# One expert of eight computed for all tokens instead of gathered and scattered, in a one-core attention and mixture-of-experts layer

## The chip, the cores and the metric

The kernel runs on one core of a Trainium2 chip. The metric is the device time of one execution in microseconds (us); less is better. A core has five engines that work side by side, each with its own queue of instructions in program order: PE (TensorE, matrix products), DVE (VectorE), ACT (ScalarE), POOL (GpSimd, which here also issues the indirect DMAs) and SP (SyncE, which here only issues DMAs). They wait for one another through semaphores.

## What is computed

A layer on 16 x 256 = 4096 tokens of width 128, all in float32: attention with 16 heads, a residual and a layer norm, and then a mixture of eight experts in which each expert chooses its tokens, again with a residual and a layer norm. The second half is the one that matters here (x is what the first layer norm left):

```python
n = b * l; k = n * 2 // 8                    # 4096 tokens, 1024 for each of 8 experts
xt = x.reshape(n, h)
S = jax.nn.sigmoid(xt @ Wg).T
G, I = jax.lax.top_k(S, k)
ex = xt[I]
hid = gelu(einsum('ekh,ehf->ekf', ex, W1) + b1[:, None, :])      # 128 -> 512
out = (einsum('ekf,efh->ekh', hid, W2) + b2[:, None, :]) * G[..., None]   # 512 -> 128
new_x = zeros_like(xt).at[I.reshape(-1)].add(out.reshape(-1, h))
x = layernorm(x + new_x)
```

An expert therefore works on 1024 of the 4096 tokens, and a token may be taken by several experts or by none.

## The kernel before

The core runs one hand-written program for each engine; nothing reorders it. The attention takes the first 340 us or so. Then the rows of x, normalised, lie in SBUF as `rows` (128 partitions x 32 tiles x 136: 128 values and eight gates of a token; token number = 128 x tile + partition). SP stores them twice in DRAM: into `summed` (128 values, line 340), to which the experts' results are added later, and into `x1_table` (with the gates, line 342), from which the rows are gathered.

A search on DVE and PE finds each expert's threshold, and one-hot matrices (DVE line 1104, scaled by token numbers on POOL line 486 or ACT line 607, multiplied on PE line 831) turn the choice into lists of 1024 token numbers, `index`. This is done in two groups: experts 0 and 1, then experts 2 to 7 (`GROUPS`, `BLOCKS`). The semaphore `found` counts the finished groups; the products of the experts wait for its value 2.

The expert stage works in 16 blocks, two of 512 tokens for each expert:

- POOL gathers the rows of a block with four indirect DMAs of 128 tokens each (`gather`, line 497).
- PE transposes them (`turn`, line 818), DVE copies the result out (`copy_turned`, line 1131).
- PE multiplies by the first weights (`up`, line 858: four products of 128x512), ACT applies gelu to each (line 619), PE multiplies by the second weights (`down`, line 873: 16 products of 128x128, in four chunks c). `turn` of block blk + 2 stands before the fourth chunk of `down(blk)`.
- DVE adds the bias (`add_up`, line 1171) and scales each chunk by the gate (line 1179), and POOL adds it to `summed` in DRAM by an indirect DMA with addition (`scatter`, line 507), again four for each block.

Each float32 product is two matmul instructions in the trace, so a block shows as 8 transposes or fewer, 8 matmuls of `up` and 32 of `down`. The order of PE is: `up(blk-1, (2, 3))`, `up(blk, (0, 1))`, `down(blk-1)`. The order of POOL's queue is: gather 0, gather 1, gather 2, half of scatter 0, half of gather 3, the rest of scatter 0, the rest of gather 3, scatter 1, then for each expert e from 4 on gather e and scatter e - 2, and at the end the last two scatters. `gather(e)` waits until both blocks of expert e - 2 are transposed and its gates kept; a scatter waits until the expert before it has landed entirely and until DVE has made its chunk.

When every expert has been scattered, SP reads `summed` back into `xc_all` in four quarters (line 353), DVE takes the statistics of each tile of 128 tokens (lines 1191, 1194), ACT and DVE normalise (lines 625, 1163), and SP stores the output in quarters (line 357). For this last part a partition holds 32 tokens that follow one another in DRAM (`(p t) d -> p t d`), so that a quarter is one run of 4096 bytes for each partition.

Of the kernel before, what the change touches and what calls it, by code (L numbers as in the profile page):

```python
# [5 lines left out]
P = 128  # L6
ALU = mybir.AluOpType
# [27 lines left out]
GROUPS = [(0, 2), (2, 6)]  # L35
# [3 lines left out]
BLOCKS = [[(0, 2)], [(2, 4), (6, 2)]]  # L39
# [52 lines left out]
def post_ln_layer(nc, x, Wq, bq, Wl, bl, Wk, bk, Wv, bv, Wo, bo, Wg, W1, b1, W2, b2, out):  # L92
    with ExitStack() as ctx:
# [139 lines left out]
        y_out = v_ones[:].rearrange("p s j h c -> p (s j h c)").rearrange("p (s k d) -> p s k d", s=2, k=CHUNKS)  # L233
        f_stats, f_mv = stats, sb("f_mv", [P, TILES, 2])
# [21 lines left out]
        SCATTERED = 16 * CHUNKS  # L256

        block = ctx.enter_context(nc.Block())

        def product_of(first, n):  # L260

            at = {0: ps_second[:, 0, 0:64], 2: ps_second[:, 1, 0:128], 6: ps_second[:, 0, 64:128]}[first]
            return at[0:32 * n]
# [20 lines left out]
        summed_rows = summed.rearrange("(p t) d -> p t d", p=P)  # L284
        out_rows = out.rearrange("b s d -> (b s) d").rearrange("(p t) d -> p t d", p=P)
# [7 lines left out]
        def _(sp):  # L293
# [44 lines left out]

            sp.wait_ge(rows_scaled, TILES)
# [4 lines left out]
            for e in range(2, EXPERTS):  # L344
# [17 lines left out]
        def _(pool):  # L362
# [166 lines left out]
        def _(act):  # L529
# [83 lines left out]
            for blk in range(2 * EXPERTS):  # L613
                for f in range(FBLK):
# [23 lines left out]
        def _(pe):  # L638
# [240 lines left out]
            for blk in range(1, 2 * EXPERTS):  # L879
                up(blk - 1, (2, 3))  # L880
                up(blk, (0, 1))
                down(blk - 1)
            up(2 * EXPERTS - 1, (2, 3))
            down(2 * EXPERTS - 1)
# [3 lines left out]
        def _(dve):  # L888
# [293 lines left out]
            for blk in range(2, 2 * EXPERTS + 2):  # L1182
                if blk < 2 * EXPERTS:
                    copy_turned(blk)
                add_up(blk - 2)


            for q in range(4):
                dve.wait_ge(f_in[q], 16)
                for t in range(QT * q, QT * (q + 1)):  # L1190
# [30 lines left out]
```

## Time and profile before

| | us |
|---|---|
| median of 3 runs | 622.97 |
| lowest and highest | 621.88, 624.23 |
| profiled execution, its time | 624.74 |
| its span in the trace | 623.0 |

All times of the trace are in us from the start of the span. A busy share is the time in which an engine executes, which says nothing of whether anybody waits for it. The granted clock is the mean of TensorE's clock in a stretch, as a share of 2.4 GHz: 1.00 is 2.4 GHz and 0.50 is 1.2 GHz. "issue" as the cause of an idle time is a gap in which the engine waited for nothing that the profile shows.

### The profile page before, as it was taken

What the parts mean: (1) busy time and instruction counts of PE and PEld (TensorE: products, weight loads), DVE (VectorE), ACT (ScalarE), POOL (GpSimd) and SP (SyncE); (2) the same over time, 40 slices, a digit from 0 to 9 for tenths busy, and PEclk for the clock granted to TensorE, in tenths of its full rate; (3) what the DMA queues carried; (4) which work ended last, traced back from release to release, by engine and by line L of the source; (5) the groups of instructions that cost most, each with busy time, mean ns of one, the idle gap of its engine ahead of it and who ended that gap; (6) DMA issues with size and microseconds to landing.
All of it is one profiled execution on the core that took longest, in us unless ns stands there. A gap on an engine that the chain in (4) does not pass through costs nothing.

```text
span 623.0 us, 9377 instructions
## 1 busy us (share of the span) xinstructions
PE 453.9 (73%) x3415; PEld 323.1 (52%) x3415; DVE 328.5 (53%) x862; ACT 268.7 (43%) x508; POOL 298.1 (48%) x343
## 2 busy tenths in 40 slices
PE   5537999999899999999996112899987594586000
PEld 2125676776667777677763001457765373465000
DVE  7236586767668676788843888813321131132025
ACT  2202666666566666666664800633331131122006
POOL 5373452727234272721000003678887787887730
PEclk9999999999899999999998555569997897879555
DMA  3556252543615354261020280123453343433353
GB/s 90 133 149 148 92 131 93 125 133 72 186 36 121 104 124 134 66 174 37 3 84 22 67 211 1 31 58 79 79 73 61 61 74 65 60 41 34 30 152 138
DMA packets 50076, 55.62 MB, mean 89 GB/s; under 512 B 14732, under 2 KB 40303, under 8 KB 49135
## 3 DMA queue, kind: packets, MB, share of 16 engines
q0 software_dynamic: 28688, 38.10, 29.1%
q1 hardware_dynamic: 17978, 15.26, 8.3%
q10 hardware_dynamic: 3364, 1.66, 0.9%
q8 instruction: 28, 0.46, 0.3%
q14 instruction: 18, 0.14, 0.1%
HBM read 30.41 MB, written 24.25 MB: 88 GB/s over the span
## 4 chain that ended last, share of the span: by engine, by line
PE 49%; POOL 17%; DMA 12%; DVE 10%; issue 6%; ACT 4%; POOLq 0%; ACTq 0%; DVEq 0%; SPq 0%
PE banks L733 9%; POOL summed L507 9%; PE banks L719 9%; PE banks L705 7%; PE banks L858 5%; PE banks L873 5%; DMA q_stack<-shift_t 4%; DMA q_split<-q_lo 4%; POOL taken L497 4%; DVE hT L1034 3%; PE banks L664 2%; PE banks L669 2%; DVE hT L1104 1%; PE banks L831 1%; PE banks L655 1%
## 5 line engine op out<-in xcount | busy, mean ns | idle before, releaser
L590 ACT ACTIVATE probs<-banks 128x512 f32<-128x512 f32 x256 | 147.1, 603 | 114.0 <-PE banks L719 110.5
L909 DVE TENSOR_REDUCE row_max<-banks 128x2 f32<-128x512 f32 x256 | 167.3, 686 | 40.0 <-PE banks L705 38.2
L705 PE MATMUL banks<-k_stack,q_stack 128*128 128x256 f32 x512 | 120.5, 321 | 15.1 <-DMA q_stack<-q_split 15.1
L719 PE MATMUL banks<-q_stack,k_stack 128*128 128x256 f32 x512 | 108.5, 294 | 7.7 <-DMA q_stack<-shift_t 6.4
L507 POOL DMA_INDIRECT summed<-v_ones,index x64 | 100.4, 1569 | 22.8 <-issue 17.4
L705 PEld LDWEIGHTS banks<-k_stack,q_stack 128*128 128x128 f32 x512 | 81.8, 200 | 24.7 <-issue 19.5
L619 ACT ACTIVATE hT<-banks,b_cols 128x512 f32<-128x512 f32 x64 | 43.9, 687 | 110.8 <-PE banks L858 110.8
L719 PEld LDWEIGHTS banks<-q_stack,k_stack 128*128 128x128 f32 x512 | 79.1, 191 | 16.7 <-ACT probs L590 9.1
L423 POOL DMA_DIRECT2D q_stack<-q_split x64 | 35.0, 553 | 98.8 <-PE banks L719 90.2
L497 POOL DMA_INDIRECT taken<-x_table,index x64 | 64.0, 1000 | 23.5 <-issue 18.9
L733 PE MATMUL banks<-probs,v_ones 128*32 128x256 f32 x1024 | 69.4, 389 | 0.5 <-ACT probs L590 0.5
L873 PEld LDWEIGHTS banks<-w_buf,hT 128*128 128x128 f32 x512 | 64.1, 201 | 8.8 <-issue 7.2
L873 PE MATMUL banks<-w_buf,hT 128*128 128x128 f32 x512 | 65.6, 284 | 0.8 <-ACT hT L619 0.8
L1131 DVE COPY k_hi<-banks 128x512 f32<-128x512 f32 x8 | 5.5, 692 | 74.7 <-PE banks L818 74.7
L486 POOL TENSOR_TENSOR hT<-hT,token_id 128x1024 f16<-128x1024 f16 x2 | 5.6, 2812 | 77.2 <-DVE hT L1104 77.2
L921 DVE TENSOR_SCALAR shift_t<-banks 8x128 fp32r<-8x128 f32 x64 | 17.8, 279 | 46.6 <-PE banks L664 44.6
L733 PEld LDWEIGHTS banks<-probs,v_ones 128*32 128x32 f32 x1024 | 26.9, 110 | 20.5 <-ACT probs L590 0.7
L818 PE MATMUL banks<-ident,taken 128*128 128x128 f32 x64 | 12.7, 333 | 30.2 <-DMA taken<-x_table,index 30.2
L858 PE MATMUL banks<-q_hi,w_buf 128*128 128x512 f32 x64 | 33.7, 653 | 0.0
L858 PE MATMUL banks<-k_hi,w_buf 128*128 128x512 f32 x64 | 32.9, 643 | 0.4 <-DVE index L1123 0.4
L607 ACT ACTIVATE hT<-hT,token_id 128x192 f16<-128x192 f16 x32 | 11.9, 443 | 37.9 <-DVE hT L1104 37.9
L818 PEld LDWEIGHTS banks<-ident,taken 128*128 128x128 f32 x64 | 9.0, 170 | 31.1 <-DMA taken<-x_table,index 31.0
(187 smaller groups left out, 560.1 us busy)
## 6 DMA issues: line engine op xcount, KB each, us to landing
q_stack<-q_split POOLq DMA_DIRECT2D x64, 128.0 KB, 3.1
k_stack<-k_split POOLq DMA_DIRECT2D x7, 1024.0 KB, 7.5
k_split<-k_hi POOLq DMA_DIRECT2D x16, 256.0 KB, 5.7
q_split<-q_hi POOLq DMA_DIRECT2D x16, 256.0 KB, 7.7
w_buf<-in_L_ffn_W SPq DMA_DIRECT2D x16, 256.0 KB, 2.9
x_table<-rows SPq DMA_DIRECT2D x1, 2176.0 KB, 14.6
k_split<-k_lo POOLq DMA_DIRECT2D x8, 256.0 KB, 10.8
q_split<-q_lo POOLq DMA_DIRECT2D x8, 256.0 KB, 10.1
```

Source lines behind the costliest of these rows:

```text
L423: g.dma_start(q_stack[32 * r:32 * r + 32, b % SLOTS, r].bitcast(F32), q_split[b // 2 % 2, r, :, :, :, b % 2].rearrange("t d g i -> (t d) g i")
L497: g.indirect_dma_start(taken[:, side, c], None, x1_table, bass.IndirectOffsetOnAxis(ap=index[:, e, c:c + 1], axis=0)).then_inc(taken_in[2 ...
L507: g.indirect_dma_start(summed, bass.IndirectOffsetOnAxis(ap=index[:, e, c:c + 1], axis=0), y_out[:, e % 2, c], None, compute_op=ALU.add).t ...
L590: s.activation(probs[:, NR * (m % 2) + r], ps_second[:, head % 2], ACT.Exp, scale=SCALE).then_inc(exp_done, 1)
L619: s.activation(hT[:, blk % 2, f], ps_up[:, f], ACT.Gelu, bias=b1_cols[:, col:col + 1]).then_inc(gelu_done, 1)
L705: mm = t_.matmul(ps_first[:, u % 3, i * SEQ:(i + 1) * SEQ], q_stack[:, b % SLOTS, r, gg, i * P:(i + 1) * P], k_stack[:, ring, gg, side], s ...
L719: mm = t_.matmul(ps_second[:, u % 2, j * SEQ:(j + 1) * SEQ], k_stack[:, ring, gg, side, j * P:(j + 1) * P], q_stack[:, b % SLOTS, r, gg], ...
L733: mm = t_.matmul(ps_pv[32 * gg:32 * gg + 32, r // 2], v_ones[:, b % 2, j, head_of(r, gg)], probs[:, NG * (m % 2) + gg, j * SEQ:(j + 1) * SEQ],
L818: mm = t_.transpose(ps_turn[:, c * P:(c + 1) * P], taken[:, e % 2, 4 * hb + c, 0:D], ident[:])
L858: t_.matmul(ps_up[:, f], w1_buf[:, e % 2, f * P:(f + 1) * P], taken_t[blk % 2], start=True, stop=True).then_inc(up_full, 1)
L873: mm = t_.matmul(ps_second[:, blk % 2, c * P:(c + 1) * P], hT[:, blk % 2, f, c * P:(c + 1) * P], w2_buf[:, e % 2, f], start=(f == 0), stop ...
L909: v.tensor_reduce(row_max[:, m % NG, 2 * r:2 * r + 2], ps_first[:, u % 3].rearrange("p (i j) -> p i j", i=2), AX, ALU.max).then_inc(first_ ...
```

## The change

Expert 7 is no longer gathered and scattered. Its feed-forward part is computed for all 4096 tokens, in eight blocks of 512 tokens, directly from `rows` in SBUF, and is multiplied by a gate that is zero for the tokens that expert 7 did not choose (`dense_gate` = gate x selection). The results stay in SBUF in `xc_all`. The other seven experts go on as before, in 14 blocks.

- PE: the blocks of the dense expert are woven into the first ten steps of the loop. They share one bank of PSUM (`dense_bank`) for the transposed rows, each of the four first products, and the second product, one after the other. ACT copies the transposed rows out and applies four gelus for each block; DVE adds the bias and multiplies by the gate (`take_dense`).
- SP loads the two weight matrices of expert 7 before it stores `summed`, and does not load them later.
- The second group of one-hot matrices has five experts instead of six.
- At the end `summed` is read into `acc`, a buffer of its own, and DVE adds it to `xc_all` before the statistics (four additions of 128x1024). The read and the store of the output now go by tiles of 128 tokens: `(t p) d -> p t d`, eight runs of 512 bytes for each partition and quarter.

```diff
-GROUPS = [(0, 2), (2, 6)]
+SPARSE = EXPERTS - 1
+DENSE = SPARSE
+GROUPS = [(0, 2), (2, SPARSE - 2)]
-BLOCKS = [[(0, 2)], [(2, 4), (6, 2)]]
+BLOCKS = [[(0, 2)], [(2, 4), (6, SPARSE - 6)]]
...
+        dense_w1, dense_w2 = v_stage[:].rearrange("p a b -> p (a b)"), xT[:].rearrange("p (c d) -> p c d", c=FBLK)
+        dense_h, dense_x = probs[:, 0:FBLK], probs[:, FBLK]
+        dense_bank = ps_pv.rearrange("p r i -> p (r i)")
+        dense_gate = sb("dense_gate", [P, TILES])
+        acc = q_stack[:, 1].rearrange("p r g i -> p (r g i)").bitcast(F32).rearrange("p (t d) -> p t d", d=D)
...
-        summed_rows = summed.rearrange("(p t) d -> p t d", p=P)
-        out_rows = out.rearrange("b s d -> (b s) d").rearrange("(p t) d -> p t d", p=P)
+        summed_rows = summed.rearrange("(t p) d -> p t d", p=P)
+        out_rows = out.rearrange("b (s p) d -> p (b s) d", p=P)
...
+            sp.wait_ge(v_ready, 2 * BATCHES)
+            sp.dma_start(dense_w1, W1[DENSE]).then_inc(dense_w_in, 16)
+            made(sp, ("v", PAIRS - 1))
+            sp.dma_start(dense_w2, W2[DENSE].rearrange("(c f) h -> f c h", f=P)).then_inc(dense_w_in, 16)
...
-            for e in range(EXPERTS):
+            for e in range(SPARSE):
                 sp.wait_ge(scattered[e], SCATTERED)
             for q in range(4):
-                sp.dma_start(xc_all[:, q * QT:(q + 1) * QT], summed_rows[:, q * QT:(q + 1) * QT]).then_inc(f_in[q], 16)
+                sp.dma_start(acc[:, q * QT:(q + 1) * QT], summed_rows[:, q * QT:(q + 1) * QT]).then_inc(f_in[q], 16)
...
-            for e in range(4, EXPERTS):
+            for e in range(4, SPARSE):
                 gather(e)
                 scatter(e - 2)
-            scatter(EXPERTS - 2)
-            scatter(EXPERTS - 1)
+            scatter(SPARSE - 2)
+            scatter(SPARSE - 1)
...
+            def dense(i):
+                act.wait_ge(dense_turned, i + 1)
+                s.copy(dense_x, dense_bank).then_inc(dense_copied, 1)
+                for f in range(FBLK):
+                    act.wait_ge(dense_up, FBLK * i + f + 1)
+                    if f == 0 and i:
+                        act.wait_ge(dense_down, i)
+                    col = FBLK * DENSE + f
+                    s.activation(dense_h[:, f], dense_bank, ACT.Gelu, bias=b1_cols[:, col:col + 1]).then_inc(dense_gelu, 1)
+            gelu(0, (0, 1))
+            for blk in range(1, SPARSE_BLOCKS + 1):
+                gelu(blk - 1, (2, 3))
+                if blk < SPARSE_BLOCKS:
+                    gelu(blk, (0, 1))
+                if blk <= DENSE_BLOCKS:
+                    dense(blk - 1)
...
                 for c in range(4):
-                    if c == TURN_CHUNK and blk + 2 < 2 * EXPERTS:
+                    if c == TURN_CHUNK and blk + 2 < SPARSE_BLOCKS:
                         turn(blk + 2)
                     for f in range(FBLK):
                         mm = t_.matmul(ps_second[:, blk % 2, c * P:(c + 1) * P], hT[:, blk % 2, f, c * P:(c + 1) * P],
                                        w2_buf[:, e % 2, f], start=(f == 0), stop=(f == FBLK - 1))
-                mm.then_inc(down_full, 1)
+                    if c == 3:
+                        mm.then_inc(down_full, 1)
+                    if c and blk < DENSE_BLOCKS:
+                        dense_first(blk, c - 1)
+            def dense_turn(i):
+                if i == 0:
+                    pe.wait_ge(rows_scaled, TILES)
+                else:
+                    pe.wait_ge(dense_added, i)
+                for c in range(4):
+                    mm = t_.transpose(dense_bank[:, c * P:(c + 1) * P], rows[:, 4 * i + c, 0:D], ident[:])
+                mm.then_inc(dense_turned, 1)
+            def dense_first(i, f):
+                if f == 0:
+                    if i == 0:
+                        pe.wait_ge(dense_w_in, 32)
+                    pe.wait_ge(dense_copied, i + 1)
+                else:
+                    pe.wait_ge(dense_gelu, FBLK * i + f)
+                t_.matmul(dense_bank, dense_w1[:, f * P:(f + 1) * P], dense_x, start=True, stop=True).then_inc(dense_up, 1)
+            def dense_second(i):
+                pe.wait_ge(dense_gelu, FBLK * i + FBLK)
+                for c in range(4):
+                    for f in range(FBLK):
+                        mm = t_.matmul(dense_bank[:, c * P:(c + 1) * P], dense_h[:, f, c * P:(c + 1) * P], dense_w2[:, f],
+                                       start=(f == 0), stop=(f == FBLK - 1))
+                mm.then_inc(dense_down, 1)
...
+            for blk in range(1, SPARSE_BLOCKS + 1):
                 up(blk - 1, (2, 3))
-                up(blk, (0, 1))
+                if 2 <= blk < DENSE_BLOCKS + 2:
+                    dense_first(blk - 2, FBLK - 1)
+                    dense_second(blk - 2)
+                if blk < SPARSE_BLOCKS:
+                    up(blk, (0, 1))
+                if blk <= DENSE_BLOCKS:
+                    dense_turn(blk - 1)
                 down(blk - 1)
...
+            def take_dense(i):
+                these = xc_all[:, 4 * i:4 * i + 4]
+                dve.wait_ge(dense_down, i + 1)
+                v.tensor_tensor(these, dense_bank.rearrange("p (c d) -> p c d", c=4),
+                                b2_all[:, DENSE:DENSE + 1].to_broadcast([P, 4, D]), ALU.add).then_inc(dense_added, 1)
+                dve.wait_ge(dense_added, i + 1)
+                v.tensor_tensor(these, these, dense_gate[:, 4 * i:4 * i + 4].unsqueeze(2).to_broadcast([P, 4, D]),
+                                ALU.mult).then_inc(dense_gated, 1)
+            for blk in range(2, SPARSE_BLOCKS + 2):
+                if 3 <= blk < DENSE_BLOCKS + 3:
+                    take_dense(blk - 3)
+                if blk < SPARSE_BLOCKS:
                     copy_turned(blk)
                 add_up(blk - 2)
...
             for q in range(4):
                 dve.wait_ge(f_in[q], 16)
+                these = slice(QT * q, QT * (q + 1))
+                v.tensor_tensor(xc_all[:, these], xc_all[:, these], acc[:, these], ALU.add).then_inc(acc_added, 1)
+                dve.wait_ge(acc_added, q + 1)
```

## Rows read from the trace of the kernel before

**Rows 1.** The page, busy time, share of the span and instructions of each engine.

```profile
PE 453.9 (73%) x3415; PEld 323.1 (52%) x3415; DVE 328.5 (53%) x862; ACT 268.7 (43%) x508; POOL 298.1 (48%) x343
```

**Rows 2.** Chain that ended last, 355 to 623: start us, us, what.

```profile
467.87 0.94 POOL taken L497
469.12 2.53 DMA taken<-x_table,index
471.69 1.11 PE banks L818 x4
472.81 1.71 PE banks L873 x8
```

**Rows 3.** Timeline of POOL, 410 to 600: start, us, engine, line, what [idle before].

```profile
454.11 1.55 POOL L507 DMA_INDIRECT summed<-v_ones,index  x1 [0.31 <-issue]
...
470.37 0.94 POOL L497 DMA_INDIRECT taken<-x_table,index  x1 [0.30 <-issue]
...
533.14 1.56 POOL L507 DMA_INDIRECT summed<-v_ones,index  x1 [0.30 <-issue]
...
596.94 1.55 POOL L507 DMA_INDIRECT summed<-v_ones,index  x1 [0.30 <-issue]
```

**Rows 4.** Timeline of PE, one block of the expert stage.

```profile
429.40 1.88 PE L858 MATMUL banks<-k_hi,w_buf 128*128 128x512 f32 x4
...
432.84 2.84 PE L873 MATMUL banks<-w_buf,hT 128*128 128x128 f32 x24
435.52 0.60 PE L818 MATMUL banks<-ident,taken 128*128 128x128 f32 x4
435.95 1.06 PE L873 MATMUL banks<-w_buf,hT 128*128 128x128 f32 x8
436.85 1.88 PE L858 MATMUL banks<-q_hi,w_buf 128*128 128x512 f32 x4
```

**Rows 5.** Who waited, PE alone, 410 to 600: us, times, longest.

```profile
PE banks L818 <- DMA taken<-x_table,index: 30.2, 4, 8.6
```

**Rows 6.** Busy time by stretch, then granted clock, DMA share and GB/s.

```profile
409.80:422.10 12.30, 12.29 (x49) 7.62 (x50) 1.32 (x3) 5.30 (x7) 9.41 (x10) 0.76 0.24 57
422.10:466.00 43.90, 43.35 (x253) 31.68 (x251) 13.74 (x38) 16.50 (x24) 35.67 (x28) 1.00 0.46 78
```

**Rows 7.** Timeline, the last two blocks: the handing over between engines.

```profile
567.28 0.69 ACT L619 ACTIVATE hT<-banks,b_cols 128x512 f32<-128x512 f32 x1 [0.17 <-PE banks L858]
...
568.02 3.84 PE L873 MATMUL banks<-w_buf,hT 128*128 128x128 f32 x32 [0.78 <-ACT hT L619]
...
571.89 0.69 DVE L1171 TENSOR_TENSOR kq_full<-banks,b_all 128x512 f32<-128x512 f32 x1 [3.85 <-PE banks L873]
...
572.91 1.62 POOL L507 DMA_INDIRECT summed<-v_ones,index  x1 [0.30 <-DVE v_ones L1179]
```

**Rows 8.** Groups of instructions by shape, 378 to 409: busy us, mean ns.

```profile
L1104 DVE TENSOR_TENSOR probs<-iota,slot_a 128x768 f16<-128x768 f32 x8 | 7.6, 948 | 0.0
...
L1104 DVE TENSOR_TENSOR probs<-iota,slot_a 128x1024 f16<-128x1024 f32 x2 | 2.4, 1215 | 0.0
```

**Rows 9.** Timeline of the end: statistics on DVE, normalising on ACT.

```profile
604.25 1.64 DVE L1191 BATCH_NORM_STATS2 stats<-xc_all 128x6 f32<-128x128 f32 x8 [30.75 <-DMA xc_all<-summed]
...
612.52 1.64 DVE L1191 BATCH_NORM_STATS2 stats<-xc_all 128x6 f32<-128x128 f32 x8
...
615.15 4.72 ACT L625 ACTIVATE xc_all<-xc_all,f_bias,f_rstd 128x128 f32<-128x128 f32 x12
```

**Rows 10.** DMA, GB/s in 40 slices of 353 to 376: stores of short runs.

```profile
GB/s 0 0 0 262 300 304 301 305 303 302 302 305 301 244 314 305 306 313 305 309 304 289 285 286 283 285 283 286 145 0 0 0 0 0 0 0 0 0 0 0
```

**Rows 11.** DMA, GB/s in 40 slices of 598 to 623: the end.

```profile
GB/s 0 16 89 1 0 72 170 262 360 419 413 380 341 420 413 105 0 0 0 0 0 0 0 413 419 7 0 85 400 354 0 0 151 406 282 0 275 406 157 0
```

**Rows 12.** Groups by shape, ACT: the table load before the gelus.

```profile
L619 ACT ACT_TABLE_LOAD x1 | 1.3, 1283 | 6.6 <-PE banks L858 6.6
```

More of the change, by code:

```diff
@@ L233, in post_ln_layer @@
         y_out = v_ones[:].rearrange("p s j h c -> p (s j h c)").rearrange("p (s k d) -> p s k d", s=2, k=CHUNKS)
+        dense_w1, dense_w2 = v_stage[:].rearrange("p a b -> p (a b)"), xT[:].rearrange("p (c d) -> p c d", c=FBLK)
[3 more added lines that the diff above has]
+        acc = q_stack[:, 1].rearrange("p r g i -> p (r g i)").bitcast(F32).rearrange("p (t d) -> p t d", d=D)
+        dense_w_in, dense_turned, dense_copied = sem("dense_w_in"), sem("dense_turned"), sem("dense_copied")
+        dense_up, dense_gelu, dense_down = sem("dense_up"), sem("dense_gelu"), sem("dense_down")
+        dense_added, dense_gated, gate_made = sem("dense_added"), sem("dense_gated"), sem("gate_made")
+        acc_added = sem("acc_added")
         f_stats, f_mv = stats, sb("f_mv", [P, TILES, 2])
@@ L256, in post_ln_layer @@
         SCATTERED = 16 * CHUNKS
+        SPARSE_BLOCKS, DENSE_BLOCKS = 2 * SPARSE, TILES // 4
         block = ctx.enter_context(nc.Block())
@@ L262, in product_of @@
             at = {0: ps_second[:, 0, 0:64], 2: ps_second[:, 1, 0:128], 6: ps_second[:, 0, 64:128]}[first]
-            return at[0:32 * n]
+            return at[0:32 * n, 0:32 * n]
         def bank_of(job):
@@ L342, in _ @@
             sp.dma_start(x1_table.rearrange("(t p) d -> p t d", p=P), rows[:]).then_inc(table_out, 16)
-            for e in range(2, EXPERTS):
+            for e in range(2, SPARSE):
                 sp.wait_ge(up_full, 8 * (e - 1))
@@ L611, in _, with gelu @@
             act.wait_ge(b1_out, 1)
-            for blk in range(2 * EXPERTS):
-                for f in range(FBLK):
+            def gelu(blk, fs):
+                for f in fs:
                     act.wait_ge(up_full, FBLK * blk + f + 1)
@@ L874, in down @@
                                        w2_buf[:, e % 2, f], start=(f == 0), stop=(f == FBLK - 1))
-                mm.then_inc(down_full, 1)
+                    if c == 3:
[25 more added lines that the diff above has]
+                mm.then_inc(dense_down, 1)
             pe.wait_ge(found, 2)
             up(0, (0, 1))
-            for blk in range(1, 2 * EXPERTS):
+            for blk in range(1, SPARSE_BLOCKS + 1):
                 up(blk - 1, (2, 3))
-                up(blk, (0, 1))
+                if 2 <= blk < DENSE_BLOCKS + 2:
[5 more added lines that the diff above has]
+                    dense_turn(blk - 1)
                 down(blk - 1)
-            up(2 * EXPERTS - 1, (2, 3))
-            down(2 * EXPERTS - 1)
         @block.vector
@@ L1180, in add_up @@
                                     None, ALU.mult).then_inc(y_made, 1)
-            for blk in range(2, 2 * EXPERTS + 2):
-                if blk < 2 * EXPERTS:
+            def take_dense(i):
+                these = xc_all[:, 4 * i:4 * i + 4]
+                dve.wait_ge(dense_down, i + 1)
+                if i == 0:
+                    dve.wait_ge(rows_scaled, TILES)
+                v.tensor_tensor(these, dense_bank.rearrange("p (c d) -> p c d", c=4),
[3 more added lines that the diff above has]
+                                ALU.mult).then_inc(dense_gated, 1)
+            dve.wait_ge(gates_made, 1)
+            v.tensor_tensor(dense_gate[:].unsqueeze(2), rows[:, :, D + DENSE:D + DENSE + 1], sel[:, :, DENSE:DENSE + 1],
+                            ALU.mult).then_inc(gate_made, 1)
+            dve.wait_ge(gate_made, 1)
+            for blk in range(2, SPARSE_BLOCKS + 2):
+                if 3 <= blk < DENSE_BLOCKS + 3:
+                    take_dense(blk - 3)
+                if blk < SPARSE_BLOCKS:
                     copy_turned(blk)
                 add_up(blk - 2)
+            dve.wait_ge(dense_gated, DENSE_BLOCKS)
             for q in range(4):
                 dve.wait_ge(f_in[q], 16)
+                these = slice(QT * q, QT * (q + 1))
+                v.tensor_tensor(xc_all[:, these], xc_all[:, these], acc[:, these], ALU.add).then_inc(acc_added, 1)
+                dve.wait_ge(acc_added, q + 1)
                 for t in range(QT * q, QT * (q + 1)):
```

## The prediction, made before the changed kernel was run

> **What bounds the kernel now.** The busy shares come first: PE 73%, POOL 48% of the span [rows 1]. They name no bound of the expert stage, so the chain of waits is read next. In the stage it runs along POOL's queue, and whenever it leaves POOL it goes from a gather over its landing (2.5 us) to PE's transposes, which had been waiting for it [rows 2]. POOL's timeline shows why: the gathers and scatters stand back to back, a gather costs 0.94 + 0.30 = 1.24 us and a scatter 1.55 + 0.31 = 1.86 us [rows 3]. A block (four of each) costs POOL 12.4 us, an expert 24.8. The last scatter starts at 596.94, and from there to the end of the span are 26.06 us that hold landing, read back, norm and store.
>
> PE is the other engine to watch. One block on PE, from one pair of first products to the same place of the next, takes 436.85 - 429.40 = 7.45 us, with no gap [rows 4]: four products of `up` (3.44 us), 16 of `down` (3.57), four transposes (0.44). That is the price at the full clock; from 422 to 466 the granted clock is 1.00, and in the first 12.3 us of the stage 0.76 on the mean [rows 6]. PE stands idle for 30.2 us in the stage, all of it for gathers to land [rows 5]. So POOL is the bound with 12.4 us a block, and PE has 5 us of slack in each.
>
> **The change part by part: what leaves POOL.** Eight gathers and eight scatters: 8 x 1.24 + 8 x 1.86 = 24.8 us. If POOL stayed the bound, its last scatter would start at 572.1.
>
> **What PE gets.** A block of the dense expert has the products of an ordinary block: 7.45 us. Eight are added, two ordinary blocks leave. In the steps in which both are present, one turn of the loop is 14.9 us of PE work for one ordinary block, against POOL's 12.4. There PE becomes the bound, before any wait is counted.
>
> **What PE waits for in such a turn.** The dense block has a single bank of PSUM, so each step on PE waits for ACT or DVE to read the last one. From the rows of the last blocks: ACT's last gelu starts at 567.28 and ends at 567.97, PE starts at 568.02, 0.05 later; ACT starts some 0.2 after the product ends (0.17 idle between gelus that wait for products); DVE starts 0.03 after PE's last product and takes 0.69, and POOL starts 1.02 us after DVE's start [rows 7]. One step product, gelu, next product therefore takes 0.2 + 0.69 + 0.05 = 0.94 us of other work on PE if it is to be hidden. Between the four dense first products stand: a chunk of `down` (0.89): 0.05 us too short; a chunk and the transposes (1.33): hidden; two products `up` (1.72): hidden. Before the second dense product nothing stands: 0.94 us of idle PE, and 0.1 for the weight load that it no longer hides (32 matmuls took 3.84 after the wait in rows 7, 3.73 by the pace of a block). The copy of the transposed rows must end within the transposes and two chunks, 0.44 + 1.78 = 2.2 us; ACT needs 0.89 for the gelu ahead of it, 0.69 and 0.05, so 1.6: hidden. `dense_turn` waits for DVE's addition (0.72), behind 1.72 us of `up`: hidden. ACT and DVE have under 7 and under 5 us of work in a turn. Sum: 14.9 + 1.05 = 15.95 us for each turn.
>
> **When the stage starts.** `up` starts at 409.8 behind the second group of one-hots [rows 6]. That group loses one expert of six. DVE's one-hots of 128x768 take 0.95 us each and become 128x640; from 1215 ns for 1024 columns and 948 for 768 follow about 0.81 [rows 8], so up to 16 x 0.13 = 2.1 us less, if DVE paces the group. PE multiplies at the half clock there and may be the pace; the lower end is nothing. I take 1.2, and 408.6 as the start.
>
> **Where PE is then.** Before, the first `down` ended at 422.1, 12.3 us after the start. The dense transposes, two first products and the short wait in front of its end add 2.2: 408.6 + 14.5 = 423.1. Seven turns later `down` of block 7 ends at 423.1 + 7 x 15.95 = 534.8. DVE has its first chunk ready 1.05 us later: 535.8. POOL is waiting: its work for an expert (24.8 us) is 7 us less than PE's two turns (31.9), and it was starved for as much in each expert before, since gather and scatter alternate in its queue and each waits for PE.
>
> **From there to the last scatter** POOL has the second half of scatter 3, gather 6 and scatters 4, 5, 6. That is the very sequence that before began at 533.14 (second half of scatter 4, gather 7, scatters 5, 6, 7) and had its last scatter at 596.94: 63.8 us [rows 3]. PE is ahead of it by then: its remaining six blocks cost some 7 us each without dense work and end near 584, and the last scatters begin after that. So the last scatter starts at 535.8 + 63.8 = 599.6, 2.7 us later than before. The 24.8 us are gone: PE's turns ate them.
>
> **The end.** 26.06 us as before, and four additions of 128x1024 on DVE. Nothing in the trace adds two such tiles from SBUF; the nearest row is the one-hot of 128x1024, 1215 ns [rows 8]; the lower bound is 0.95, the row of 768 columns, the upper the same row and 0.2 of waiting, 1.4. DVE is in line: the statistics of a quarter follow those of the one before with no gap but DVE's own work (604.25 to 612.52 are three quarters' worth of statistics with their scales), and the last 4.72 us of ACT wait for the last statistics [rows 9]. I take 4 x 1.2 = 4.8 us (3.8 to 5.6).
>
> The read and the stores now have runs of 512 bytes. Such stores ran at 300 to 306 GB/s [rows 10], the present runs of 4096 bytes at 410 to 420 [rows 11]. A quarter is 0.524 MB: 1.75 us against 1.27. Only the first read and the last store are in line: 0.5 us each, 1.0 together (0 to 2.5: no row has a read of such runs of this size; the other quarters land under DVE's 4 us). The Trainium skill, in "DMA: Bandwidth & Descriptors" (Specifications), puts the smallest transfer for line rate at 512 bytes. Line rate here would make this term 0; the two rows speak against it, and I go by them.
>
> **Sum.** 599.6 + 26.06 + 4.8 + 1.0 = 631.5 us of span, 8.5 more than 623.0. The profiled execution took 624.74, 1.77 above the median of 622.97; by the difference the median becomes 622.97 + 8.5 = 631.5.
>
> The dense weights' loads, the gate (one small DVE instruction) and SP's two new waits cost nothing: the attention's values are ready long before `rows` is scaled, and PE needs the weights 60 us later. If that cover were gone, two loads of 256 KB, some 3 us each, would stand ahead of the table.
>
> **The rivals.**
> *POOL stays the bound, and it gets faster.* If a turn of PE fitted in 12.4 us, the last scatter would start at 572.1, and the time would be 572.1 + 31.9 = 604. For it: POOL is the bound today and loses 24.8 us, and PE has 30 us idle. Against: 22 blocks x 7.45 = 164 us of PE against 190 of the old stage look as if they fit, but in the first nine turns they come at 14.9. The result turns at 14.6 us a turn (then the last scatter is 9 us earlier, which pays the end), under PE's bare 14.9; cheaper products or dense work overlapped with less array time would be needed.
> *The waits of the dense block are hidden.* If PE has no idle, seven turns save 7 x 1.05 = 7.3: 624.2, no change. For it: a matmul queue that runs ahead. Against: the bank must be read before it is written.
> *ACT changes tables between copy and gelu.* A load costs 1.28 us [rows 12]. Two in each turn: the copy has 0.6 us of slack, the first gelu 0: 0.7 + 1.3 = 2.0 us in each turn, 7 turns and a first: 631.5 + 15 = 646. No row speaks for or against it: none shows a copy after a gelu. The Trainium skill, in "ScalarE: Activation LUTs" (Table sets: the hidden batching unit), has copy in every set of functions; by it this rival is void.
> *More idle in each turn.* A weight load not hidden at each of the six changes between dense and ordinary work, or waits that add up on ACT: 0.7 us a turn, 637.
>
> **How the numbers follow.** Likeliest, PE's turns of about 16 us: 0.72, with its own range from 628 to 635.5. More idle: 0.10. Tables: 0.05. Hidden waits: 0.08. POOL as bound: 0.05. The bounds of the unknown terms are start -0.9 to +1.2, additions -1.0 to +0.8, runs -1.0 to +1.5, and 0.7 us for each 0.1 us of a turn. The range 626 to 640 leaves out the first rival, the tables and part of the hidden waits. 0.5% is 3.1 us, about what a measurement of this kernel can tell from no change. Faster by more: 0.05. Within: the hidden waits and a corner of the likeliest, 0.09. Slower: 0.86.
>
> **What would show each step.** PE: seven turns of 15.9 us between about 423 and 535, with one idle of about 1 us, ended by ACT, before each dense second product. POOL: idle of some 7 us in each expert, ended by DVE's results, until 536, and none from there but for landings; last scatter at about 599.6. Start of `up` at 408.6. At the end four additions of 1.1 to 1.2 us, and stores at 300 GB/s. The prediction is wrong if a turn is under 15.2 or over 16.7 us, if POOL idles after 540 for PE, if the clock is under 0.95 in the turns, or if DVE's additions find cover.

## The result, and the profile of the changed kernel

The changed kernel took 633.13 us (median of 4 runs, 629.81 to 635.60), the kernel before 622.51 in the runs beside it; the ratio is 1.0142, with a 95% interval of 1.0094 to 1.0190. A second measurement gave 1.0142 again (1.0100 to 1.0184). (The medians alone divide to 1.0171 here and to 1.0120 in the second measurement; both lie within the intervals.) The prediction was 631.5 us, in a range of 626 to 640, that is 8.5 us more: slower, as forecast, and 1.4% are 8.8 us, nearly the forecast size. The profiled execution took 632.36 us, its span is 630.6.

First the page, its row of busy times, which answers to [rows 1]:

```profile
PE 489.6 (78%) x3671; PEld 347.7 (55%) x3671; DVE 335.1 (53%) x869; ACT 286.5 (45%) x540; POOL 276.5 (44%) x327
```

PE has 36 us more work, POOL 22 less. The list of who waited, 405 to 605, shows where the idle time has gone:

```profile
DVE xc_all L1261 <- PE banks L942: 51.3, 8, 6.5
...
POOL summed L524 <- DVE v_ones L1252: 25.0, 8, 7.8
...
POOL taken L514 <- DVE gates L1208: 8.0, 2, 7.7
...
PE banks L942 <- ACT probs L648: 6.2, 8, 0.8
```

In [rows 5] PE waited 30.2 us for gathers. That wait is gone, and POOL now waits 33 us for results of DVE, which has them from PE. What PE itself still waits for are eight times 0.78 us for ACT, ahead of the dense second product.

One turn of the loop on PE with a dense block in it, which answers to [rows 4] (L935 and L942 are the dense first and second products, L924 the dense transposes; each float32 product is two matmuls):

```profile
424.97 3.84 PE L942 MATMUL banks<-xT,probs 128*128 128x128 f32 x32 [0.78 <-ACT probs L648]
428.65 1.88 PE L895 MATMUL banks<-k_hi,w_buf 128*128 128x512 f32 x4
430.37 0.60 PE L924 MATMUL banks<-ident,rows 128*128 128x128 f32 x4
430.81 1.95 PE L910 MATMUL banks<-w_buf,hT 128*128 128x128 f32 x16
432.59 1.02 PE L935 MATMUL banks<-probs,v_stage 128*128 128x512 f32 x2
433.45 1.05 PE L910 MATMUL banks<-w_buf,hT 128*128 128x128 f32 x8
434.39 1.12 PE L935 MATMUL banks<-probs,v_stage 128*128 128x512 f32 x2
435.36 0.60 PE L855 MATMUL banks<-ident,taken 128*128 128x128 f32 x4
435.79 1.06 PE L910 MATMUL banks<-w_buf,hT 128*128 128x128 f32 x8
436.69 1.02 PE L935 MATMUL banks<-probs,v_stage 128*128 128x512 f32 x2
437.55 1.88 PE L895 MATMUL banks<-k_hi,w_buf 128*128 128x512 f32 x4
439.26 1.02 PE L935 MATMUL banks<-probs,v_stage 128*128 128x512 f32 x2
441.06 3.84 PE L942 MATMUL banks<-xT,probs 128*128 128x128 f32 x32 [0.78 <-ACT probs L648]
...
537.60 3.84 PE L942 MATMUL banks<-xT,probs 128*128 128x128 f32 x32 [0.78 <-ACT probs L648]
```

From one dense second product to the next are 441.06 - 424.97 = 16.09 us, and the seven turns to 537.60 are 16.09 each. The profile shows no other wait in a turn. The granted clock from 421 to 537 is 1.00.

POOL's timeline, the places where it waits for something other than its own issue, answers to [rows 3]:

```profile
437.56 1.01 POOL L514 DMA_INDIRECT taken<-x_table,index  x1 [7.72 <-DVE gates L1208]
...
470.36 1.55 POOL L524 DMA_INDIRECT summed<-v_ones,index  x1 [7.79 <-DVE v_ones L1252]
...
502.53 1.55 POOL L524 DMA_INDIRECT summed<-v_ones,index  x1 [7.36 <-DVE v_ones L1252]
...
534.71 1.55 POOL L524 DMA_INDIRECT summed<-v_ones,index  x1 [7.36 <-DVE v_ones L1252]
...
598.79 1.56 POOL L524 DMA_INDIRECT summed<-v_ones,index  x1 [0.30 <-issue]
```

Once in each expert POOL stands for 7.4 to 7.8 us. From 534.71 on it is the bound again, and its last scatter starts 64.08 us later, where the kernel before took 63.80 for the same sequence [rows 3].

The end, a timeline that answers to [rows 9]:

```profile
602.14 3.89 SPq L370 DMA_DIRECT2D q_stack<-summed  x4
606.32 1.23 DVE L1283 TENSOR_TENSOR xc_all<-xc_all,q_stack 128x1024 f32<-128x1024 f32 x1 [21.84 <-DMA q_stack<-summed]
...
609.81 1.19 DVE L1283 TENSOR_TENSOR xc_all<-xc_all,q_stack 128x1024 f32<-128x1024 f32 x1
611.04 1.64 DVE L1286 BATCH_NORM_STATS2 stats<-xc_all 128x6 f32<-128x128 f32 x8
...
622.26 4.72 ACT L662 ACTIVATE xc_all<-xc_all,f_bias,f_rstd 128x128 f32<-128x128 f32 x12
```

The additions stand in DVE's line. The read and the stores run at 283 to 292 GB/s, in the same 40-slice view as [rows 11]:

```profile
GB/s 0 76 9 0 110 224 348 313 289 292 289 291 290 254 7 0 0 0 0 0 0 3 283 290 100 0 0 131 290 255 0 0 0 268 289 120 274 291 112 0
```

The span can be cut at three marks that both kernels have: the first one-hot on DVE, the first `up` on PE, the last scatter on POOL. This row of the changed kernel's timeline is the first mark:

```profile
378.30 1.23 DVE L1177 TENSOR_TENSOR hT<-iota,slot_b 128x1024 f16<-128x1024 f32 x1
```

| part, us | before | after | difference | predicted |
|---|---|---|---|---|
| start to first one-hot | 379.62 | 378.30 | -1.3 | 0 |
| to first `up` | 30.19 | 27.69 | -2.5 | -1.2 |
| to last scatter | 187.13 | 192.80 | +5.7 | +3.9 |
| to the end | 26.06 | 31.81 | +5.8 | +5.8 |
| span | 623.0 | 630.6 | +7.6 | +8.5 |

The first part holds nothing of the change but SP's two loads of dense weights, issued at 322.12 and 322.67. In the twelve profiled executions of this study it lies between 377.2 and 382.4 us, with one exception named below; the two without these loads took 379.6 and 382.4, so they cost nothing that shows. The experiments are therefore compared by the time from the first one-hot to the end: 243.4 us for the kernel before, 252.3 for the changed one. Each of these times is of one profiled execution. The ratios beside them are of whole runs.

One thing in the compared part varies by itself. The first `up`s begin at the lower clock, and how soon it rises differs: their first eight matmuls took 6.74 us in the changed kernel and between 5.10 and 6.76 in the other profiles. Where PE is the bound, a difference there is a difference of the whole; it is named where it matters.

### The profile page after: what moved, and what is told of

Same layout as the page of the kernel before. It is cut to its first block, busy times and chain, and to the rows that moved or that the text cites. A ratio compares the mean times of both kernels' runs of the same rounds, so it can differ in the third digit from the quotient of the medians.

```text
span 630.6 us, 9910 instructions
## 1 busy us (share of the span) xinstructions
PE 489.6 (78%) x3671; PEld 347.7 (55%) x3671; DVE 335.1 (53%) x869; ACT 286.5 (45%) x540; POOL 276.5 (44%) x327
## 4 chain that ended last, share of the span: by engine, by line
PE 63%; DMA 14%; DVE 11%; ACT 5%; POOL 3%; issue 3%; POOLq 0%; ACTq 0%; DVEq 0%; SPq 0%
DMA q_stack<-shift_t 9%; PE banks L770 8%; PE banks L756 8%; PE banks L895 8%; PE banks L910 7%; PE banks L742 7%; PE banks L942 5%; PE banks L935 5%; DVE hT L1107 2%; DMA q_split<-q_lo 2%; POOL summed L524 2%; PE banks L701 2%; PE banks L706 1%; DVE hT L1177 1%; PE banks L692 1%
## 5 line engine op out<-in xcount | busy, mean ns | idle before, releaser
L524 POOL DMA_INDIRECT summed<-v_ones,index x56 | 87.9, 1569 | 43.1 <-DVE v_ones L1252 25.0
L514 POOL DMA_INDIRECT taken<-x_table,index x56 | 55.0, 983 | 28.0 <-issue 14.9
L637 ACT ACTIVATE hT<-banks,b_cols 128x512 f32<-128x512 f32 x56 | 37.4, 686 | 54.9 <-PE banks L895 54.9
L910 PEld LDWEIGHTS banks<-w_buf,hT 128*128 128x128 f32 x448 | 53.7, 192 | 7.8 <-issue 6.2
L910 PE MATMUL banks<-w_buf,hT 128*128 128x128 f32 x448 | 55.7, 275 | 0.8 <-ACT hT L637 0.8
L648 ACT ACTIVATE probs<-banks,b_cols 128x512 f32<-128x512 f32 x32 | 22.0, 687 | 52.2 <-PE banks L935 52.2
L942 PEld LDWEIGHTS banks<-xT,probs 128*128 128x128 f32 x256 | 29.2, 192 | 12.8 <-ACT probs L648 12.8
L942 PE MATMUL banks<-xT,probs 128*128 128x128 f32 x256 | 30.7, 278 | 6.2 <-ACT probs L648 6.2
L935 PE MATMUL banks<-probs,v_stage 128*128 128x512 f32 x64 | 33.6, 606 | 0.0
L1261 DVE TENSOR_TENSOR xc_all<-banks,b_all 128x512 f32<-128x512 f32 x8 | 5.5, 691 | 51.3 <-PE banks L942 51.3
## 6 DMA issues: line engine op xcount, KB each, us to landing
x_table<-rows SPq DMA_DIRECT2D x1, 2176.0 KB, 14.6
```

Of the source, the lines that this page charges most:

```text
L514: g.indirect_dma_start(taken[:, side, c], None, x1_table, bass.IndirectOffsetOnAxis(ap=index[:, e, c:c + 1], axis=0)).then_inc(taken_in[2 ...
L524: g.indirect_dma_start(summed, bass.IndirectOffsetOnAxis(ap=index[:, e, c:c + 1], axis=0), y_out[:, e % 2, c], None, compute_op=ALU.add).t ...
L935: t_.matmul(dense_bank, dense_w1[:, f * P:(f + 1) * P], dense_x, start=True, stop=True).then_inc(dense_up, 1)
L942: mm = t_.matmul(dense_bank[:, c * P:(c + 1) * P], dense_h[:, f, c * P:(c + 1) * P], dense_w2[:, f], start=(f == 0), stop=(f == FBLK - 1))
```

## The experiments

**1. Without the dense blocks.** The eight dense blocks are left out on PE, ACT and DVE, so expert 7 is missing from the output; the rest stays.

```diff
-                if blk <= DENSE_BLOCKS:
-                    dense_turn(blk - 1)
+                if blk - 1 in BESIDE:          # BESIDE = ()
+                    dense_turn(BESIDE.index(blk - 1))
```

(and so at the five other places)

> The changed kernel with every dense block left out (no turns, products, gelus, additions of the eight dense blocks; expert 7 is therefore missing from the output, while the read back, the four additions and the stores stay). Theory, that PE's turns with a dense block in them set the pace: without them POOL is the bound again at 12.4 us a block, PE shows idle for gathers, the last scatter starts near 569 instead of 598.8, and the span is near 601. Rival, that gathers and scatters themselves or the end are what costs: the span stays above 615.

Measured: ratio 0.9636 (0.9596 to 0.9676), span 599.5. The last scatter started at 567.67, and 222.3 us passed from the first one-hot to the end, 30.0 less than with the dense blocks. Its list of waits on PE alone:

```profile
PE banks L856 <- DMA taken<-x_table,index: 22.7, 3, 8.2
```

PE waits for gathers again, as in [rows 5]. So 14 blocks by themselves are worth 21 us over 16, end included, and it is the dense blocks that take them and 9 us more. This run leaves them out on ACT and DVE too; that PE's part is what counts, experiment 6 shows.

**2. The idle before the second product hidden.** Two steps of PE's order are moved, the work is the same.

```diff
                 if 2 <= blk < DENSE_BLOCKS + 2:
                     dense_first(blk - 2, FBLK - 1)
-                    dense_second(blk - 2)
                 if blk < SPARSE_BLOCKS:
                     up(blk, (0, 1))
-                if blk <= DENSE_BLOCKS:
-                    dense_turn(blk - 1)
+                if 2 <= blk < DENSE_BLOCKS + 2:
+                    dense_second(blk - 2)
                 down(blk - 1)                 # within it, behind chunk 0: dense_turn
```

> The changed kernel with two steps of PE's order moved: the two products up(blk, (0, 1)) go ahead of the dense second product, and the dense transposes go behind the first chunk of down. The work is the same. Theory, that the 0.78 us of idle and the uncovered weight load before the dense second product are in line in each turn: a turn becomes 15.0 to 15.1 us instead of 16.1, the last scatter starts near 591.5, the span falls by 7.3 us to about 623. Rival, that the idle is covered by something else or that the wait reappears at the moved transposes: less than 2 us.

Measured: ratio 1.0017 (0.9988 to 1.0045), 246.0 us from the first one-hot, 6.3 less. PE's timeline, two second products in sequence:

```profile
428.57 3.73 PE L944 MATMUL banks<-xT,probs 128*128 128x128 f32 x32
...
443.77 3.73 PE L944 MATMUL banks<-xT,probs 128*128 128x128 f32 x32
```

No wait stands before them, the turn is 15.20 us instead of 16.09, and seven turns give 7 x 0.89 = 6.2 us, which is the whole gain. The expected turn was 15.0 to 15.1. What was hidden was in line. It was itself 1.05 us, as the timeline of the changed kernel has it: a product whose next one starts 0.86 later ends its share at 439.26 + 0.86 = 440.12, the second product starts at 441.06, 0.94 later, and its 32 matmuls take 3.68 us to the next product instead of the 3.57 that they take here, 0.11 more. The gain is 0.89, since the moved transposes and the products beside them now stand some 0.15 us further apart in sum.

**3. The dense blocks spread.** The dense blocks stand beside other ordinary blocks.

```diff
-                    if c and blk < DENSE_BLOCKS:
-                        dense_first(blk, c - 1)
+                    if c and blk in BESIDE:    # BESIDE = (0, 1, 3, 5, 6, 8, 10, 12)
+                        dense_first(BESIDE.index(blk), c - 1)
```

> The changed kernel with the eight dense blocks beside the ordinary blocks 0, 1, 3, 5, 6, 8, 10, 12 instead of 0 to 7. The work is the same. Theory, that it is the place of the dense work that starves POOL (turns of 16 us against 12.4 for POOL at first, 7.4 later): the two come nearly into step, the last scatter starts near 589 and the span is near 621, 10 us less. Rival, that PE's total work sets the end wherever it stands: within 3 us of the changed kernel. If PE's clock falls in new gaps, the gain is less.

Measured: ratio 0.9990 (0.9960 to 1.0020), 242.3 us from the first one-hot, 10.0 less. The last scatter started at 587.98 (589 expected). The instructions are the same and so is PE's work (490.4 us busy against 489.6); only their place changed. The changed kernel was slow in part because PE's load lay at the front, where POOL needed PE's results most.

**4. The layout of the read and the stores alone,** in the kernel before.

```diff
-        summed_rows = summed.rearrange("(p t) d -> p t d", p=P)
-        out_rows = out.rearrange("b s d -> (b s) d").rearrange("(p t) d -> p t d", p=P)
+        summed_rows = summed.rearrange("(t p) d -> p t d", p=P)
+        out_rows = out.rearrange("b (s p) d -> p (b s) d", p=P)
```

> The kernel before with only the layout of the read and the stores changed (tiles of 128 tokens, runs of 512 bytes instead of 4096). Theory: 0.3 to 0.5 us more for the first read to land and 0.5 for the last store, stores at about 290 GB/s instead of 415: 0.8 to 1.0 us, a ratio near 1.0015. Rival, that runs of 512 bytes go at line rate: 0, and the same GB/s as before. Second rival, that reads of short runs are much slower than stores: 3 us or more.

Measured: ratio 1.0017 (0.9992 to 1.0042), which alone tells nothing from no change. Its trace tells more: from the last scatter (599.56) to the end (626.3) 26.74 us passed instead of 26.06, so the layout costs 0.7 us. That two single profiles can tell this apart is seen from the eight that have the changed kernel's end (the changed kernel twice, experiments 1, 2, 3, 5, 6 and 7): there this part takes 31.7 to 31.9 us. GB/s in 40 slices of its last 27 us:

```profile
GB/s 84 0 32 65 0 33 125 253 348 321 289 289 290 291 289 291 269 20 0 0 0 0 130 291 291 65 1 280 291 206 0 138 291 291 74 290 291 179 0 0
```

Both directions run at 290 GB/s with runs of 512 bytes, where runs of 4096 reached 410 to 420 [rows 11]. The theory's 0.8 to 1.0 us were a little too much, and both rivals fall, line rate as well as slow reads.

**5. Both moves together.** The edits of experiments 2 and 3.

> The two moves of the earlier experiments together: dense blocks beside the ordinary blocks 0, 1, 3, 5, 6, 8, 10, 12, and in PE's order the two products up(blk, (0, 1)) ahead of the dense second product and the dense transposes behind the first chunk of down. Same work and same results. Counted from the start of the one-hots (so that the attention's own variation drops out), the changed kernel took 252.3 us to its end. Theory, that PE's work of some 164 us and its waits set the end and the two gains add up: 236 us, 16 less, a ratio of about 0.985 to the kernel before. Rival, that the gains overlap (both shorten the same wait of POOL): 241 to 242, as with the spreading alone.

Measured: ratio 0.9880 (0.9848 to 0.9912), 234.0 us from the first one-hot, 18.3 less than the changed kernel. The two gains add up to 16.3; that this profile shows 2.0 more is for the most part the clock in the first `up`s, here and in the changed kernel:

```profile
405.99 6.74 PE L895 MATMUL banks<-k_hi,w_buf 128*128 128x512 f32 x8 [0.43 <-DVE index L1196]
...
407.22 5.10 PE L896 MATMUL banks<-k_hi,w_buf 128*128 128x512 f32 x8 [0.43 <-DVE index L1198]
```

The granted clock in the ten us from there was 0.69 and 0.86. Without these 1.6 us the gain is 16.7, and by the ratios (1.0142 less 0.9880) it is 16. The gains add up, and the rival falls. The same work in another order turns a loss of 1.4% into a gain of 1.2%.

**6. Cheaper dense products.** The dense operands are rounded to float32r, in a part of `q_stack` that is free by then.

```diff
-                s.copy(dense_x, dense_bank).then_inc(dense_copied, 1)
+                s.copy(low_x, dense_bank).then_inc(dense_copied, 1)
...
-                t_.matmul(dense_bank, dense_w1[:, f * P:(f + 1) * P], dense_x, start=True, stop=True).then_inc(dense_up, 1)
+                t_.matmul(dense_bank, low_w1[:, f * P:(f + 1) * P], low_x, start=True, stop=True).then_inc(dense_up, 1)
```

(and `low_h`, `low_w2` in the second product)

> The changed kernel, its order untouched, with the dense expert's two products in float32r instead of float32 (operands rounded by ACT and by two copies on DVE; the result of expert 7 is a little less exact). The attention's float32r products of 256 columns start 0.21 us apart, against 0.43 for the 256 columns of half a float32 product pair, so PE should need 1.7 us for the four first products instead of 3.4 and 1.8 for the second instead of 3.6. Theory, that PE's turn against POOL's 12.4 us decides: a turn becomes 12.6 to 12.9 us, POOL is hardly starved, 252.3 falls to 227 to 229 us from the start of the one-hots, a ratio of 0.97. Rival, that the waits through the single bank set the turn whatever the products cost: it stays above 14.5 us and the gain under 12 us.

Measured: ratio 0.9701 (0.9665 to 0.9737), 224.4 us from the first one-hot, 27.9 less. PE's timeline from second product to second product (L940 and L947 are the dense products, now one matmul each; the program's names of their operands are all `q_stack`):

```profile
435.68 2.00 PE L947 MATMUL banks<-q_stack 128*128 128x128 f32 x16 [0.78 <-ACT q_stack L653]
...
441.43 0.48 PE L940 MATMUL banks<-q_stack 128*128 128x512 f32 x1
441.75 1.05 PE L915 MATMUL banks<-w_buf,hT 128*128 128x128 f32 x8
...
444.59 1.88 PE L900 MATMUL banks<-q_hi,w_buf 128*128 128x512 f32 x4
445.91 0.80 PE L940 MATMUL banks<-q_stack 128*128 128x512 f32 x1
447.48 2.00 PE L947 MATMUL banks<-q_stack 128*128 128x128 f32 x16 [0.78 <-ACT q_stack L653]
```

The turn is 11.80 us, under POOL's 12.4, with the same 0.78 us of idle in it. POOL waits 0.94 us once for the gates and is not starved again. So the waits through the single bank do not set the turn; the products did. ACT and DVE keep their instructions in a turn, with results in another type, so it was PE's part of the dense work that made the turn. The turn came out 0.8 us lower than the 12.6 expected. A part is that a first product costs 0.32 us (441.43 to 441.75) and not 0.43. The larger part was not in the expected sum: ordinary float32 products that stand right ahead of a float32r one take less. The four matmuls of `up` before the last dense first product take 1.32 us (444.59 to 445.91), where in the changed kernel they took 1.71 (437.55 to 439.26). Why is open. 1.6 us of the 27.9 are again the clock in the first `up`s (5.11 us instead of 6.74).

**7. Cheaper products and both moves.** The edits of experiments 2, 3 and 6.

> The float32r products together with the two moves (spread dense blocks, reordered PE). Theory, that POOL is the bound again and nothing on PE matters then: 225 to 227 us from the start of the one-hots, within 3 us of the run without dense blocks (222.3) and within 2.5 of the float32r kernel without the moves. Rival, that PE still counts: 4 us or more less than the float32r kernel without the moves.

Measured: ratio 0.9695 (0.9663 to 0.9727), which can't be told from 0.9701 without the moves, and 224.3 us from the first one-hot, a little under the expected 225. Once a turn is below POOL's pace, PE's order is worth little. That the profile of experiment 6 has the same time (224.4) says less than it seems, since its first `up`s took 5.11 us and these 6.70. The profile of experiment 9, whose kernel is that of experiment 6 up to the last scatter, had 6.69: from the first `up` to the last scatter it took 166.25 us (405.77 to 572.02), this kernel 164.66 (415.71 to 580.37). So the moves may still be worth 1.6 us, against 16 with float32 products. (In the profiled execution of this kernel the granted clock fell in the attention, to 0.82 between 74 and 92 us where experiment 6 had 1.00, and its first one-hot stands at 388.0; the 224.3 us lie behind that.)

**8. Without the additions at the end.** The four additions are left out of the changed kernel, so that the output lacks the residual and the gathered experts.

```diff
-                v.tensor_tensor(xc_all[:, these], xc_all[:, these], acc[:, these], ALU.add).then_inc(acc_added, 1)
-                dve.wait_ge(acc_added, q + 1)
```

> The changed kernel without the four additions at the end (the output then lacks the residual and the seven gathered experts; the read, the statistics and the stores stay). Theory, that each addition is in line on DVE: the time from the start of the first read to the end falls by 4 x 1.25 = 5.0 us, 252.3 to 247.3 us from the start of the one-hots. Rival, that they are covered by reads landing or by ACT: under 2 us.

Measured, in one run: 246.9 us from the first one-hot, 5.4 less, and 26.66 us from the last scatter (601.14) to the end (627.8) instead of 31.81: 5.15 for four additions. What is left are the 26.06 of the kernel before and 0.6 us, which agrees with the 0.7 of the layout. The rival falls.

**9. Three additions on POOL.** From the kernel of experiment 6.

```diff
+            pool.wait_ge(dense_gated, DENSE_BLOCKS)
+            for q in range(1, 4):
+                these = slice(QT * q, QT * (q + 1))
+                pool.wait_ge(f_in[q], 16)
+                g.tensor_tensor(xc_all[:, these], xc_all[:, these], acc[:, these], ALU.add).then_inc(pool_added, 1)
```

> The kernel with float32r dense products, and the additions of the last three quarters at the end moved from DVE to POOL, which is idle there (same results). POOL's addition of 128x512 float32 took 1.28 us, so a quarter of 128x1024 takes 2.6, against the 3 us that DVE and ACT need for a quarter without its addition. Theory, that the additions cost only because they stand in DVE's line: three of them leave it, 3.6 us less from the last scatter to the end (31.9 to 28.3), a ratio of about 0.964 to the kernel before. Rival, that POOL slows DVE or is itself late: under 1.5 us, or longer statistics on DVE (1.64 us for eight tiles before).

Measured: ratio 0.9683 (0.9643 to 0.9723), which can't be told from 0.9701 of experiment 6. From the last scatter (572.02) to the end (602.9) 30.9 us passed, 1.0 less and not 3.6: the theory of this run falls. Timeline of POOL and DVE there:

```profile
581.52 6.93 POOL L552 TENSOR_TENSOR xc_all<-xc_all,q_stack 128x1024 f32<-128x1024 f32 x3 [7.94 <-DMA q_stack<-summed]
...
583.89 1.65 DVE L1302 BATCH_NORM_STATS2 stats<-xc_all 128x6 f32<-128x128 f32 x8 [0.62 <-POOL xc_all L552]
...
586.34 2.15 DVE L1243 SCALAR_TENSOR_TENSOR f_bias<-f_mv,f_rstd 128x8 f32<-128x8 f32 x1
...
591.35 0.17 DVE L1243 SCALAR_TENSOR_TENSOR f_bias<-f_mv,f_rstd 128x8 f32<-128x8 f32 x1
```

DVE waits 0.62 us for POOL's first quarter. Then an instruction of eight columns, which takes 0.17 us elsewhere, takes 2.15, and ends at 588.49 when POOL's last addition ends (588.45). The statistics, which read one operand, keep their 1.64 us beside POOL. So an instruction of DVE with two SBUF operands waited for POOL's large one to end; the trace shows it once. The two delays, 0.62 and 1.98 us, are what is missing from the expected 3.6. The Trainium skill, in "SBUF — State Buffer" (Who interferes with whom), says that a DVE instruction with two SBUF inputs contends with a GpSimd instruction that reads SBUF, and that the ports they share are held by one of them exclusively. With that rule the trace agrees.

**10. The changed kernel once more,** unaltered.

> The changed kernel once more, unaltered, on the chip and in the rounds of the other run. Theory: its excess comes from the part after the one-hots start, so that this part is again 252.3 us within 0.5, wherever the attention ends in this execution (377 to 382 us in the profiled executions so far), and the ratio is 1.012 to 1.016. Rival, that the later part varies as the attention does: more than 1.5 us off.

Measured: ratio 1.0142 (1.0100 to 1.0184), 251.7 us from the first one-hot (630.4 - 378.72), 0.6 less than in the first profile and a little outside the expected 0.5. The difference is the first `up`s: TensorE's clock rose earlier (mean 0.75 in the ten us after their start against 0.69), and their first eight matmuls took 6.13 us instead of 6.74. The rest of the part repeats within 0.1.

## Why the prediction was right, point by point

**The bound changes from POOL to PE.** Right, and shown from both sides: without dense work POOL is the bound (experiment 1), with turns below 12.4 us it is again (6, 7), and with turns of 16.1 or 15.2 us the time follows the turn (2). The turns carry this because the dense work stands where POOL is waiting for it (3).

**The turn.** 16.09 us against 15.95. The work (14.9) and the wait with the weight load behind it (0.94 and 0.11) came out as predicted. What the sum lacked are 0.15 us of small gaps at the changes between kinds of product: the chunk of `down` between two dense first products lasts 0.94 us instead of 0.89 (433.45 to 434.39; the prediction names these 0.05 in its text), and the transposes follow a dense product by 0.97 instead of 0.86 (434.39 to 435.36). Seven turns make 1.0 us of the 1.8 by which this part was underestimated. The rest: 0.1 us more until the first `down` ends (at 420.60, 14.6 us after the first `up`), 0.4 between the end of `down` (533.22) and POOL's scatter, 0.3 in POOL's own sequence.

**Where the gathered time went.** Right: POOL stands for 7.4 to 7.8 us in each expert (some 7 by the prediction). That the first scatter of the last sequence starts at 534.7 where 535.8 was forecast is closer than its parts: the stage began 2.6 us earlier than the forecast 408.6, and the way from there took 1.5 us longer.

**The start of the stage.** The term was mis-sized: 2.5 us less instead of 1.2, more even than the bound of 2.1. DVE's one-hots of 128x640 took 0.82 us (0.81 predicted), which is the bound of 2.1 us for sixteen of them; DVE had no idle between them and paced the group. PE, which the prediction feared as the pace, got faster as well: eight matmuls in 1.48 us where before they took 1.70. From its last eight to the first `up` passed 3.83 us instead of 4.31, and that is the rest.

**The end.** Predicted 31.86 us from the last scatter, measured 31.81. Additions 5.15 (4.8), layout 0.7 (1.0). The prediction cited the Trainium skill's "DMA: Bandwidth & Descriptors" (Specifications) for 512 bytes as the smallest transfer for line rate and went by its rows against it; the measurement decides for the rows, 290 GB/s with runs of 512 bytes against 410 to 420 with runs of 4096.

**The rivals.** POOL as the bound: void with float32 products, and made true with float32r ones. Hidden waits: void in this order; hidden by hand they are worth 6.3 us. Table loads: the copy between two gelus shows none. From 405 to 600 ACT loads tables once before the first gelu and once for the norm, and none at its eight dense copies, which take 0.58 us each. The Trainium skill's rule in "ScalarE: Activation LUTs" (Table sets: the hidden batching unit), by which copy is in every set, agrees. More idle in each turn: 0.14 us, not 0.7.

**The total.** The span came out 0.9 us from the forecast (630.6 against 631.5), and that is partly luck. The stage began 1.3 us earlier than forecast behind its first one-hot and took 1.8 us longer after that, and the attention, whose difference the prediction put at nothing, was 1.3 us shorter in this execution. The span grew by 7.6 us, the part behind the attention by 8.9.

## What to carry to other kernels

When work moves from one engine to another, the sum over the stage says less than the turn: PE had 30 us of idle and was still made the bound, since the new work lay where each turn was already needed by the queue behind it. Lay new work out by the pace of the queue that bounds the stage, and hide the wait for a single buffer behind products that don't need it; here these two moves were worth 16 to 17 us with the same instructions. Price both engines per turn first: what pays most is a turn below the other engine's pace, and past that point order is worth little (here at most 1.6 us).

## What was not expected of the hardware

A float32r product of 128x512 starts 0.32 us before the next product, one of float32 0.86; sixteen of 128x128 take 1.84 us against 3.68, both behind the same wait. Four matmuls of a float32 product take 1.32 us instead of 1.71 when a float32r product follows them (experiment 6). An instruction of DVE with two small SBUF operands lasted 2.15 us instead of 0.17 beside a POOL addition. TensorE's clock is at its lower level (1.2 GHz) when the first `up` begins and stays there for a time that differs between executions: the first four products took 6.69 us in one profile (experiment 9) and 5.11 in another of the same stage (experiment 6), and the last scatter came 1.5 us later, counted from the first one-hot. In the kernel before the clock also fell after PE had stood for gathers (granted 0.85 from 466 to 512 and 0.86 from 512 to 574); in the changed kernel, where PE has no such wait, it was 1.00 from 421 to 584. The attention's length varied by 5 us between executions of kernels that are equal there; what sets it stays open.
